# A third transpose slot, exponents one unit ahead, and four mix banks in graph attention

**Profile.** How to read it: one execution, slowest core, us unless ns; L and a number is a source line. 1 busy time by engine, 2 the same in 40 slices (tenths; PEclk the granted TensorE clock), 3 DMA queues, 4 the chain that set the end, 5 groups by cost and what they waited for, 6 DMA issues and landing times. The chain is left out here.

```text
span 4038.6 us, 41975 instructions
## 1 busy us (share of the span) xinstructions
PE 2986.1 (74%) x12361; PEld 1810.5 (45%) x12450; DVE 1807.6 (45%) x3668; ACT 1234.4 (31%) x1974; POOL 1257.5 (31%) x1118
## 2 busy tenths in 40 slices
PE   4777677766888745533788659779768979789995
PEld 2333333345444412222555334775445545556663
DVE  4577787768165654436366341751320011311111
ACT  0467687645077710011133110650211000000000
POOL 0477677730077777740033000520100000010001
PEclk9999999978899976765889879899879989789998
DMA  7566767653287789944321010110104110136622
GB/s 284 201 193 197 205 195 223 189 180 124 81 249 219 215 311 335 323 146 137 134 79 41 20 65 24 49 52 24 49 14 121 56 48 24 71 114 224 230 87 78
DMA packets 171240, 566.68 MB, mean 140 GB/s; under 512 B 44898, under 2 KB 54498, under 8 KB 167396
## 3 DMA queue, kind: packets, MB, share of 16 engines
q0 software_dynamic: 65840, 275.56, 22.6%
q1 hardware_dynamic: 105268, 289.41, 20.3%
HBM read 566.31 MB, written 69.34 MB: 157 GB/s over the span
## 5 line engine op out<-in xcount | busy, mean ns | idle before, releaser
L829 PE MATMUL psum<-from_hot,to_hot 128*128 128x512 bf16 x2313 | 618.5, 396 | 270.8 <-DVE from_hot L738 217.3
L551 PE MATMUL psum<-weights,HT 128*128 128x384 f32 (+7 forms) x1800 | 570.7, 479 | 30.5 <-DVEq L575 14.6
L732 DVE TENSOR_TENSOR summed<-source_rows,target_rows 128x776 f32<-128x776 f32 (+1 forms) x320 | 308.9, 965 | 431.6 <-DMA target_rows<-to_rows,to_row 429.2
L697 POOL DMA_INDIRECT source_rows<-from_rows,from_row x320 | 352.3, 1101 | 475.4 <-POOLq L512 378.5
L806 ACT ACTIVATE to_hot<-distance,ones 128x640 bf16<-128x640 f16 x480 | 397.4, 828 | 264.9 <-PE psum L832 255.1
L829 PEld LDWEIGHTS psum<-from_hot,to_hot 128*128 128x128 bf16 x2400 | 218.8, 102 | 538.4 <-issue 207.6
L551 PEld LDWEIGHTS psum<-weights,HT 128*128 128x128 f32 x1800 | 339.3, 202 | 260.3 <-issue 72.7
L803 ACT ACTIVATE distance<-iota,minus_to 128x640 f16<-128x640 f16 x480 | 390.0, 813 | 186.0 <-PEq L512 186.0
L982 POOL TENSOR_SCALAR sum_t<-broad,scores 128x640 f32<-128x640 f32 x95 | 181.6, 1918 | 715.4 <-POOLq L1527 613.3
L706 POOL DMA_INDIRECT grid<-score,cell x320 | 349.3, 1092 | 163.0 <-issue 83.9
L697 POOL DMA_INDIRECT target_rows<-to_rows,to_row x320 | 327.7, 1024 | 99.5 <-issue 93.7
(11 more groups left out here) (374 smaller groups left out, 4062.0 us busy)
## 6 DMA issues: line engine op xcount, KB each, us to landing
gate<-in_L_ffn_w_gate SPq DMA_DIRECT2D x18, 2304.0 KB, 8.5
up<-in_L_ffn_w_up SPq DMA_DIRECT2D x18, 2304.0 KB, 14.0
down<-in_L_ffn_w_down SPq DMA_DIRECT2D x18, 2304.0 KB, 19.0
HT<-in_L_ffn_Wl SPq DMA_DIRECT2D x32, 768.0 KB, 9.4
weights<-in_L_gnn_W SPq DMA_DIRECT2D x8, 2304.0 KB
log_t<-log_counts SPq DMA_DIRECT2D x50, 320.0 KB, 3.4
weights_turned<-in_L_gnn_W_turned SPq DMA_DIRECT2D x36, 384.0 KB, 8.1
grid<-zeros SPq DMA_DIRECT2D x5, 2560.0 KB, 22.1
```

The lines of the kernel that those rows point to most:

```text
L551: ins = nc.tensor.matmul(m.psum[:, 3 * (u % 2) + c, 0:hi - lo], columns[:, k, t * P:(t + 1) * P], weights[:, j % 2, k, lo:hi], start=(k == ...
L697: nc.gpsimd.indirect_dma_start(out=to[:, j], out_offset=None, in_=table, in_offset=bass.IndirectOffsetOnAxis(ap=row[:, n:n + 1], axis=0)). ...
L732: added = steps.mark(nc.vector.tensor_tensor(z, source_rows[:, j], target_rows[:, j], ALU.add))
L829: nc.tensor.matmul(wide(t), to_hot[:, slot, t * P:(t + 1) * P], from_hot[:, slot, 0:512], start=first, stop=last)
```

**Timings so far.**

| | before |
|---|---|
| median of three runs | 4034.47 us (4034.18 to 4039.49) |
| the profiled execution, its span | 4040.32 us, 4038.6 us |
| attention of the first layer, transposes from, last mix from | 878.1, 978.7 us |
| attention of RGAT's first layer, first sums from, last mix from | 2523.1, 2695.5 us |

**Task.**

```python
xr = jnp.einsum('nd,rdf->rnf', x, W)
oi, oj = xr[etype, dst], xr[etype, src]
alpha = jax.nn.leaky_relu(oi @ q + oj @ k, NEG_SLOPE)
m = jax.ops.segment_max(alpha, dst, num_segments=n_nodes)
e = jnp.exp(alpha - m[dst])
z = jax.ops.segment_sum(e, dst, num_segments=n_nodes)
a = e / (z[dst] + EPS)
msg = (a[:, :, None] * oj.reshape(-1, heads, out_ch)).reshape(-1, heads * out_ch)
out = jax.ops.segment_sum(msg, dst, num_segments=n_nodes) + b
```

**Change tried.** In calls with more than one relation and heads of at most 512, the transposes have three slots (the third is banks 5 and 7) and ScalarE makes the exponents of unit u ahead of the copies of unit u-1. In calls with grids and heads of at most 512 (the first layer alone) the mix goes round four banks, 4, 6, 5 and 7, VectorE saves five units behind the scores in place of three, and eight sums of exponents are held in place of four. All else keeps its numbers.

```diff
--- before.py
+++ after.py
@@ -949,7 +949,12 @@
         score = sb("score_t", [P, 2, R, NP], F32)
         top = sb("top", [P, 2, R + 2], F32)
         probs = sb("probs", [P, 2, R, NP], F32)
-        mass = sb("mass", [P, 4, R], F32)
+        turn_banks = [(0, 1), (2, 3), (5, 7)][:3 if R > 1 and parts == 1 else 2]
+        mix_banks = [4, 6, 5, 7] if G and parts == 1 else [4, 6]
+        TS, MS = len(turn_banks), len(mix_banks)
+        LAG = MS + 1
+        HELD = 2 * MS
+        mass = sb("mass", [P, HELD, R], F32)
         share = sb("share", [P, 2, 2], F32)
         turned = sb("turned_t", [P, 2, R, NP], F32)
         with nc.Block(no_gpsimd_drain=True) as block:
@@ -1024,21 +1029,20 @@
                     s = u % 2
                     dve.wait_ge(p_ready.sem, p_ready.at(u + 1))
                     if R > 1:
-                        steps.then(nc.vector.tensor_reduce(share[:, s, 0:1], mass[:, u % 4, :], AX_X, ALU.add))
+                        steps.then(nc.vector.tensor_reduce(share[:, s, 0:1], mass[:, u % HELD, :], AX_X, ALU.add))
                         steps.then(nc.vector.tensor_scalar(share[:, s, 0:1], share[:, s, 0:1], 1e-16, None, ALU.add))
                     else:
-                        steps.then(nc.vector.tensor_scalar(share[:, s, 0:1], mass[:, u % 4, 0:1], 1e-16, None, ALU.add))
+                        steps.then(nc.vector.tensor_scalar(share[:, s, 0:1], mass[:, u % HELD, 0:1], 1e-16, None, ALU.add))
                     steps.then(nc.vector.reciprocal(share[:, s, 1:2], share[:, s, 0:1]))
                     dve.wait_ge(o_ready.sem, o_ready.at(u + 1))
                     if parts == 1:
-                        src, dst = m.psum[:, 4 + 2 * s, 0:w], out[:, t, h * w:(h + 1) * w]
+                        src, dst = m.psum[:, mix_banks[u % MS], 0:w], out[:, t, h * w:(h + 1) * w]
                     else:
                         src = m.psum[:, 4 + 2 * s:6 + 2 * s, 0:w]
                         dst = out[:, t, 0:width].rearrange("p (c w) -> p c w", c=parts)
                     nc.vector.tensor_scalar(dst, src, share[:, s, 1:2], None, ALU.mult).then_inc(o_saved.sem, 1)
 
                 units = [(t, h) for t in range(T) for h in range(Hn)]
-                LAG = 3
                 for n, unit in enumerate(units):
                     scores(*unit)
                     if n >= LAG:
@@ -1062,11 +1066,11 @@
                     act.wait_ge(x_ready.sem, x_ready.at(u + 1))
                     if u >= 2:
                         act.wait_ge(p_used.sem, p_used.at(u - 1))
-                    if u >= 4:
-                        act.wait_ge(o_saved.sem, o_saved.at(u - 3))
+                    if u >= HELD:
+                        act.wait_ge(o_saved.sem, o_saved.at(u - HELD + 1))
                     for r in range(R):
                         ins = nc.scalar.activation(probs[:, s, r], score[:, s, r], ACT.Exp, bias=top[:, s, R + 1:R + 2],
-                                                   accum_out=mass[:, u % 4, r:r + 1])
+                                                   accum_out=mass[:, u % HELD, r:r + 1])
                     ins.then_inc(p_ready.sem, 1)
 
                 def save_turned_probs(u):
@@ -1075,12 +1079,12 @@
                     for r in range(R):
                         v = u * R + r
                         act.wait_ge(t_ready.sem, t_ready.at(v + 1))
-                        b = 2 * (v % 2)
+                        b, c = turn_banks[v % TS]
                         nc.scalar.activation(turned[:, u % 2, r, 0:512], m.psum[:, b, :], ACT.Copy)
-                        nc.scalar.activation(turned[:, u % 2, r, 512:NP], m.psum[:, b + 1, 0:P], ACT.Copy).then_inc(t_saved.sem, 1)
-
-
-                lag = 1 if R == 1 else 0
+                        nc.scalar.activation(turned[:, u % 2, r, 512:NP], m.psum[:, c, 0:P], ACT.Copy).then_inc(t_saved.sem, 1)
+
+
+                lag = 1 if R == 1 or TS == 3 else 0
                 if pool_part < R:
                     last_sum(0)
                 for u in range(T * Hn):
@@ -1098,10 +1102,10 @@
                     pe.wait_ge(p_ready.sem, p_ready.at(u + 1))
                     for r in range(R):
                         v = u * R + r
-                        if v >= 2:
-                            pe.wait_ge(t_saved.sem, t_saved.at(v - 1))
+                        if v >= TS:
+                            pe.wait_ge(t_saved.sem, t_saved.at(v - TS + 1))
                         for c in range(T):
-                            b = 2 * (v % 2) + c // 4
+                            b = turn_banks[v % TS][c // 4]
                             ins = nc.tensor.transpose(m.psum[:, b, (c % 4) * P:(c % 4 + 1) * P], probs[:, u % 2, r, c * P:(c + 1) * P],
                                                       m.ident[:])
                         ins.then_inc(t_ready.sem, 1)
@@ -1110,13 +1114,13 @@
 
                 def mix(u):
                     h = u % Hn
-                    if u >= 2:
-                        pe.wait_ge(o_saved.sem, o_saved.at(u - 1))
+                    if u >= MS:
+                        pe.wait_ge(o_saved.sem, o_saved.at(u - MS + 1))
                     pe.wait_ge(t_saved.sem, t_saved.at((u + 1) * R))
                     for c in range(parts):
                         for r in range(R):
                             for k in range(T):
-                                ins = nc.tensor.matmul(m.psum[:, 4 + 2 * (u % 2) + c, 0:w], turned[:, u % 2, r, k * P:(k + 1) * P],
+                                ins = nc.tensor.matmul(m.psum[:, mix_banks[u % MS] + c, 0:w], turned[:, u % 2, r, k * P:(k + 1) * P],
                                                        values[r][:, k, h * width + c * w:h * width + (c + 1) * w],
                                                        start=(r == 0 and k == 0), stop=(r == R - 1 and k == T - 1))
                     ins.then_inc(o_ready.sem, 1)
```

**After the run.** About level: a run takes 0.32% less time than it did.

| | before | after |
|---|---|---|
| median of 11 runs each, taken together | 4035.26 us (4026.49 to 4043.62) | 4024.14 us (4012.74 to 4033.35) |
| ratio, 95% interval | | 0.9968 (0.9954 to 0.9983) |
| the profiled execution, its span | 4038.6 us | 4015.3 us |
| first layer, first transposes to last mix issued | 100.6 us | 89.0 us |
| RGAT's first layer, the same | 159.2 us | 146.7 us |

The kernel is 11.1 us faster by the medians, 0.32% by the ratio.

What follows compares the result with a forecast made beforehand. TensorE was taken to set the pace: 0.55 us saved in each of some 18 three-relation units, 10 us, plus about 1 us at the start and 0 from the first layer, gave 11 us, so 4023.5 us, range 4018 to 4033.

Steps and rivals of the forecast that it cites:

- A unit falls from 7.67 us: Attention with three relations: fifteen transposes run on, 1.77 us in place of 2.31; 0.55 us saved in some 18 units, 10 us.
- About 1 us at the start: Start of the three-relation attention: the second exponents no longer wait for the first copies, saving about 1 us.
- ScalarE and VectorE fit beneath the mix: Three-relation attention: copies and next exponents fit beneath the mix; of 80 us, ScalarE busy 56.6, VectorE 58.9, TensorE 72.5.
- the way to slower that the prediction feared: Three-relation attention: copies behind late exponents exposed, 2.6 us less 0.55 in 19 units, 39 us, 4073 us; slower given 0.04.
- Nothing from the first layer: First layer's eight-head attention: four banks relieve VectorE, which nobody waits for; expected 0 us, 1 at most.

**Why the prediction was right.**

The main cause: in the attention with three relations, TensorE no longer waits 0.60 us in each unit (a target tile and head) for ScalarE to copy a transposed relation out of its slot (two PSUM banks) before it transposes the third. With that part of the change alone the kernel took 0.9964 of the time before (0.9947 to 0.9981), and the whole change 0.9968 (0.9954 to 0.9983).

- *A unit falls from 7.67 us, by the sum of its steps, to about 7.1, since fifteen transposes run on without the 0.60 us gap.* In the traces it fell from 7.64 to 7.06. The prediction took 0.55 us in 18 units, 10 us; the trace has 0.58 us in 19 units, 11.0 us. With the third slot alone, ScalarE's order untouched, a unit took the same 7.06 us; with ScalarE's new order alone, 7.64.
- *About 1 us at the start.* From the first transposes to the first mix (the products of the values by the transposed exponents) it was 11.1 us before, 10.1 after, and 9.6 with the three-relation part alone. With the third slot alone it was 11.0, so this part is the order's, given the slot; with the new order but two slots it was 13.4. Slot and order together shorten the stretch by 12.5 us (159.2 to 146.7), the slot alone by 11.2, the order alone lengthens it by 3.0.
- *ScalarE and VectorE fit beneath the mix.* They do, and the way to slower that the prediction feared, copies exposed ahead of each unit's transposes, did not come: no copy stands among the waits of the transposes' weight loads. In 50 us of the steady stretch after the change TensorE's matmuls are busy 47.9 us, VectorE 43.7 and ScalarE 37.2. VectorE has less room than the prediction counted, since its step on the sums grew longer (last section).
- *Nothing from the first layer.* With the four banks alone the ratio was 0.9993 (0.9977 to 1.0008), and a unit there took 2.17 us at full clock and 3.79 at half clock, as before. VectorE waited 17.7 us less for the mix (22.9 to 5.2), while the mix's own idle time stayed (32.6 to 32.2 us). The interval alone does not exclude a gain of some us; that the three-relation part had the whole gain without the banks speaks against it.
- *What the prediction left out:* TensorE's clock. In the profiled pair the first layer is 11.6 us shorter, as much as the gain itself. In six executions its clock rose this long after its first transposes, and the layer took so long:

| kernel | mix banks | rise after | first transposes to last mix |
|---|---|---|---|
| the whole change | 4 | 6 us | 89.0 us |
| three-relation part alone | 2 | 22 us | 95.8 us |
| third slot alone | 2 | 21 us | 95.8 us |
| new order alone | 2 | 29 us | 99.0 us |
| before | 2 | 33 us | 100.6 us |
| four banks alone | 4 | 40 us | 103.7 us |

The length follows the rise, and the rise does not follow the banks. Up to the early rise after the change TensorE had even done the same as before it, at the same pace: the first mix, the third unit's transposes and the second mix began loading 2.9, 4.9 and 6.5 us behind the first transposes in both. The run-to-run spread of 17 us before and 21 after is of the size of this. The first layer is not its only place, as the first transposes themselves began anywhere from 873.4 to 889.0 us in these six executions. In the 35 runs of the kernel before that stood beside the experiments, time and mean granted clock have a correlation of -0.69, so the clock goes with about half of the variance there; what makes up the rest was not tested.

That the forecast, 4023.5 us, lies within 1 us of the measured 4024.14 is in part luck: the interval of the ratio allows a gain of 7 to 19 us, and the profiled pair has 12.5 us in the stretch with three relations.

The Trainium skill's page "Perfetto Trace Analysis", section "Optimizing Tensor Performance", says that independent matmul groups should rotate through different PSUM banks so that the copying out of one overlaps the next group's products. The three-relation part agrees, with 0.60 us of waiting gone from each unit. In the first layer two mix banks covered the saving already, and two more moved no time that could be measured.

**What to carry to other kernels.**

A buffer is worth the wait that it takes off the engine that sets the pace, times the units: 0.60 us of weight-load idle in each of 19 units foretold 11 us, while 17.7 us of VectorE's waiting foretold nothing. With three relations to a unit and two slots, the transposes of the third waited for the copy of the first, in either order of the copying engine; a slot for each relation took that wait away. When one profiled pair shows a gain in a stretch, look at the granted clock there first, and time the part alone.

**What the runs showed of the hardware.**

In six executions TensorE's clock stayed at half for 6 to 40 us of nearly the same, dense work of the first layer: in the kernel before, from 880 to 904 us, it was busy 7.70, 7.15 and 7.34 of each 8 us and stayed at 0.50.

GpSimd's and VectorE's work grew longer where the two ran side by side after the change. Timeline before the change, the two sums of a unit on GpSimd (POOL) and VectorE's leaky ReLU of three such sums:

```profile
2623.16 3.75 POOL L982 TENSOR_SCALAR sum_t<-broad,scores 128x640 f32<-128x640 f32 x2 [3.90 <-DVEq L1014]
...
2626.00 2.30 DVE L1005 SCALAR_TENSOR_TENSOR sum_t<-sum_t 128x640 f32<-128x640 f32 x3 [1.59 <-ACT sum_t L1057]
```

After the change:

```profile
2626.49 4.96 POOL L987 TENSOR_SCALAR sum_t<-broad,scores 128x640 f32<-128x640 f32 x2 [2.10 <-DVEq L1019]
...
2628.24 2.81 DVE L1010 SCALAR_TENSOR_TENSOR sum_t<-sum_t 128x640 f32<-128x640 f32 x3
```

Before, they overlap for 0.9 us (2626.00 to 2626.91), after, for the whole 2.81 us of VectorE's three; GpSimd's two take 1.21 us more, VectorE's three 0.51 us more. Within the kernel after the same shows: of GpSimd's two, the first, ahead of VectorE's three, takes 1.88 us and the second, beside them, 3.10; VectorE's three take 2.29 us at 2649.40, when GpSimd is done. The overlap of 0.9 us before, with GpSimd the first to start, lengthened neither (3.75 us is two times 1.88).

The Trainium skill's page "SBUF — State Buffer", section "SBUF: two separate sides", says that VectorE and GpSimd share a pair of ports, that a VectorE instruction with two SBUF inputs locks it against a GpSimd instruction that reads SBUF, and that whichever starts first has it for the whole instruction while the other is fully blocked. VectorE's leaky ReLU reads the tile as both inputs, and the trace agrees in that both grew in the long overlap. A full block it does not show: GpSimd's second sum and VectorE's three were over in 3.21 us (2628.24 to 2631.45), while one after the other they would take 4.17 (1.88 and 2.29). Spans on GpSimd are rough, so the cause stays open as far as the traces go. It cost no time, since TensorE ran its units of 7.06 us without a wait for either.
